# A graph layer on one core: a ring of five gather rounds, routing steps spread between edge rounds, and node blocks of 7, 8, 4, 3, 3 tiles

**Trace summary.** How to read it: one execution, slowest core, us unless ns; L and a number is a source line. 1 busy time by engine, 2 the same in 40 slices (tenths; PEclk the granted TensorE clock), 3 DMA queues, 4 the chain that set the end, 5 groups by cost and what they waited for, 6 DMA issues and landing times.

```text
span 915.8 us, 13582 instructions
## 1 busy us (share of the span) xinstructions
PE 636.4 (69%) x3567; PEld 487.6 (53%) x3568; DVE 366.2 (40%) x1354; ACT 205.7 (22%) x532; POOL 528.2 (58%) x576
## 2 busy tenths in 40 slices
PE   3797686753798775378879548887644897829970
PEld 2554365541576653157658336665523676718960
DVE  5613453254243335324325623332561321444554
ACT  3641000010122124012224102212400223432220
POOL 1066777737777724577754577774367740126754
PEclk9898788965699996579998679999767998879995
DMA  7352473325576513557643456653254641337964
GB/s 223 114 180 87 148 245 107 104 80 188 149 222 196 150 44 118 172 150 216 199 127 98 151 162 191 217 174 86 87 183 130 216 152 48 92 99 248 301 221 125
DMA packets 71809, 141.98 MB, mean 155 GB/s; under 512 B 13956, under 2 KB 33600, under 8 KB 71592
## 3 DMA queue, kind: packets, MB, share of 16 engines
q0 software_dynamic: 26448, 72.26, 27.5%
q1 hardware_dynamic: 32888, 57.53, 19.4%
q10 hardware_dynamic: 12384, 11.15, 3.5%
HBM read 120.14 MB, written 20.74 MB: 154 GB/s over the span
## 4 chain that ended last, share of the span: by engine, by line
PE 31%; POOL 29%; issue 16%; DVE 8%; DMA 7%; ACT 3%; PEld 2%; DVEq 1%; PEldq 1%; ACTq 1%; SPq 0%; POOLq 0%
POOL ring L658 25%; PE bank L1304 6%; PE bank L1459 6%; PE bank L1446 5%; POOL ue L689 4%; PE bank L1344 3%; DMA ue<-u_rows,tok_all 3%; PE bank L1352 2%; PE bank L1230 2%; DMA ring<-xn_rows,srct 2%; PE bank L1379 2%; PE bank L1370 1%; PE bank L1233 1%; PEld bank L1446 1%; DMA y_rows<-ye 1%
## 5 line engine op out<-in xcount | busy, mean ns | idle before, releaser
L658 POOL DMA_INDIRECT ring<-xn_rows,srct x416 | 396.1, 952 | 264.4 <-issue 128.4
L1304 PE MATMUL bank<-ring,onehot 128*64 128x256 f32 x832 | 136.2, 484 | 38.8 <-DMA ring<-xn_rows,srct 30.9
L1459 PE MATMUL bank<-w2e,hT 128*128 x568 | 149.3, 410 | 17.9 <-issue 12.2
L1446 PE MATMUL bank<-xfTe,shared 128*128 128x128 f32 x1136 | 152.4, 292 | 8.3 <-DVE xfTe L1145 8.1
L1446 PEld LDWEIGHTS bank<-xfTe,shared 128*128 128x128 f32 x1136 | 148.3, 208 | 13.7 <-DVE xfTe L1145 10.6
L950 DVE TENSOR_SCALAR onehot<-iotaP,rel,wt 128x64 f32<-128x64 f32 x416 | 100.2, 333 | 133.4 <-PE bank L1304 133.4
L841 ACT ACTIVATE hT<-bank,b1T 128x128 f32<-128x128 f32 x340 | 96.9, 368 | 243.9 <-PE bank L1446 229.8
L1145 DVE TENSOR_SCALAR xfTe<-bank,gammaT,betaT 128x128 f32<-128x128 f32 x170 | 62.0, 405 | 177.7 <-PE bank L1433 177.7
L689 POOL DMA_INDIRECT ue<-u_rows,tok_all x85 | 80.4, 946 | 91.1 <-PE bank L1433 39.8
L1459 PEld LDWEIGHTS bank<-w2e,hT 128*128 128x128 f32 x568 | 110.7, 205 | 38.6 <-issue 24.8
L1304 PEld LDWEIGHTS bank<-ring,onehot 128*64 128x64 f32 x832 | 69.5, 171 | 89.5 <-issue 40.1
(11 more groups left out here) (178 smaller groups left out, 502.5 us busy)
## 6 DMA issues: line engine op xcount, KB each, us to landing
shared<-in_W SPq DMA_DIRECT2D x71, 512.0 KB
y_rows<-ye ACTq DMA_DIRECT2D x85, 128.0 KB
ring<-xn_rows,srct POOLq DMA_INDIRECT x416
w2e<-in_W SPq DMA_DIRECT2D x1, 4096.0 KB, 17.1
xres<-in_x SPq DMA_DIRECT2D x5, 560.0 KB
xn_rows<-shared SPq DMA_DIRECT2D x5, 560.0 KB
u_rows<-shared SPq DMA_DIRECT2D x5, 560.0 KB
out<-xres SPq DMA_DIRECT2D x25, 112.0 KB
```

The costliest lines, as they stand in the source:

```text
L658: pool.indirect_dma_start(out=msg[:, r * RT + j, :], out_offset=None, in_=xn_rows, in_offset=bass.IndirectOffsetOnAxis(ap=at(j), axis=0)). ...
L1304: ins = pe.matmul(bank[6 + b][h * W:(h + 1) * W, 0:D], onehot[:, b * RT + h * G + j, :], msg[:, r * RT + h * G + j, :], start=(j == 0), st ...
L1446: ins = pe.matmul(bank[1 + k % 2][:, m * P:(m + 1) * P], w1s[:, k % S4, c, m * P:(m + 1) * P], xfTe[:, k % 2, c, :], start=(c == 0), stop= ...
L1459: ins = pe.matmul(bank[3][:, 0:D], hT[:, k % 2, m, :], w2e[:, bass.ds(e, 1), m, :].rearrange("p a d -> p (a d)"), start=(m == 0), stop=(m ...
```

**Starting point.**

| what | before |
|---|---|
| time, median of 3 | 918.11 us |
| the profiled execution | 917.69 us, span 915.8 us |
| PE busy | 636.4 us (69%) |
| POOL (GpSimd) busy | 528.2 us (58%) |
| DVE busy | 366.2 us (40%) |
| ACT busy | 205.7 us (22%) |
| granted TensorE clock, mean | 0.833 |
| DMA | 141.98 MB, mean 155 GB/s |
| chain that ended last | PE 31%, POOL 29%, issue 16% |

**Computes.**

```python
xn = layernorm(x)
msgs = edge_weight[:, None] * xn[src]
agg = segment_sum(msgs, dst, 3125)
h = (1 + eps) * xn + agg
gnn = relu(h @ w1 + b1) @ w2 + b2
# linear attention over all nodes, 8 heads of 32: k^T v / N, then q times it
p = einsum('bhnd,bhne->bhde', k, v) / seq_len
mix = einsum('bhnd,bhde->bhne', q, p) @ Wfc.T + bfc      # heads put side by side
x = x + gnn + mix
# mixture of 8 experts, top 2 by router logits
xf = layernorm(x) * gamma + beta            # the outer norm, then the block's own
w = softmax(top2(xf @ Wr + br))
y = sum_e w_e * (gelu(xf @ W1[e] + b1[e]) @ W2[e] + b2[e])    # 256 -> 512 -> 256
out = x + y
```

**Change tried.** The five blocks have 7, 8, 4, 3 and 3 tiles instead of five each, and each is again one chunk of expert work. The expert tiles per chunk become 21, 23, 15, 13, 13 instead of five times 17; both add up to 85. From round 14 on the ring has five slots: the two old ones and three in `xnT`, whose contents have been used up by then. GpSimd's gather stands two rounds ahead of the matmuls in the list of steps, as before. In a routing phase the steps are laid between five rounds and up to five expert tiles of the chunk before; ten of that chunk's tiles are kept for it. The Gram matmuls are taken out of the transpose loop and put into steps of their own, with the first edge rounds between them. `u` has one buffer of eight tiles instead of two of five. The return gathers of the first 19 node tiles are laid between the steps of the last routing, since there are now 20 pairs of slots for them instead of eight.

```diff
-BT = 5
-NB = NT // BT
+BLOCKS = (7, 8, 4, 3, 3)
+NB = len(BLOCKS)
+TILE0 = [sum(BLOCKS[:b]) for b in range(NB + 1)]
+BT = max(BLOCKS)
 RING = 2
+DEEP = 5
+LEAD = 2
+RA = 14
-READY = tuple(-(-(NG * (b0 + nb) // NB + 2) // PAIR) * PAIR for b0, nb in CHUNKS[:-1])
+READY = tuple(-(-(NG * t // NT + 2) // PAIR) * PAIR for t in FIRST[1:NCH])
+        late_msg = xnT[:].rearrange("p c n -> p (c n)")[:, 0:(DEEP - RING) * RT * D].rearrange("p (s d) -> p s d", d=D)
+        def msg_at(i):
+            return msg[:, i, :] if i < RING * RT else late_msg[:, i - RING * RT, :]
+        def slot_of(n):
+            return n % RING if n < RA else (n - RA) % DEEP
-        FR = RING * RT // 2
+        FR = DEEP * RT // 2
         PREFIX = []
+        for b in range(NB):
+            PREFIX += [("group", b), ("gram", b)]
         for n in range(1, MIX_STEPS + 1):
-            PREFIX += [("group", n - 1), ("mix", n)]
+            PREFIX += [("group", NB + n - 1), ("mix", n)]
+        def phase(c, fill, left):
+            out = []
+            def some(*kinds):
+                for other in kinds:
+                    if other:
+                        out.append(other.pop(0))
+            z, y, unit, logits, ranks, table = routing(c)
+            some(left)
+            out.append(z)
+            some(fill)
+            out.extend((y, unit))
+            some(left, fill, left)
+            out.append(logits)
+            some(left, fill)
+            out.append(ranks)
+            some(left, fill)
+            out.append(table)
+            some(fill)
+            return out + ahead(c, left)
-        EARLY = [("group", g) for g in range(G0, READY[0])]
+        KEEP = 10
+        EARLY = []
+        for n in range(R0, RA - 1):
+            EARLY.append(("round", n))
+            for _ in range(-(-(NT - 1) // (RA - 1 - R0))):
+                if mixrows:
+                    EARLY.append(mixrows.pop(0))
+        EARLY += [("round", n) for n in range(RA - 1, READY[0] // PAIR)]
         left = []
         for c in range(NCH - 1):
-            g = [("group", n) for n in range(READY[c], READY[c + 1] if c + 2 < NCH else NG)]
-            EARLY += between(routing(c), g, left)
-            EARLY += ahead(c, g, left)
+            fill = [("round", n) for n in range(READY[c] // PAIR, READY[c + 1] // PAIR if c + 2 < NCH else NR)]
+            EARLY += phase(c, fill, left)
             left = [("tile", n) for n in range(T0[c], T0[c + 1])]
-            while g:
-                EARLY += [g.pop(0), left.pop(0)]
+            now, turns = len(left) - KEEP, len(fill)
+            for n in range(turns):
+                EARLY.append(fill.pop(0))
+                for _ in range(now * (n + 1) // turns - now * n // turns):
+                    EARLY.append(left.pop(0))
+        fetches = [("fetch", t) for t in range(min(FR, FIRST[NCH - 2]))]
+        fetched, added = len(fetches), 0
+        TAIL = phase(NCH - 1, [], left) + [("tile", n) for n in range(T0[NCH - 1], T0[NCH])]
+        marks = [TAIL.index(item) for item in routing(NCH - 1)]
+        for at in reversed(marks):
+            n = len(fetches) * (marks.index(at)) // len(marks)
+            TAIL[at + 1:at + 1] = fetches[n:]
+            del fetches[n:]
             def gather(q, k):
-                r = k % RING
-                if k >= RING:
-                    pool.wait_ge(group_psum, round_no(q, k) - RING + 1)
+                r = slot_of(k)
+                if k >= RA + DEEP:
+                    pool.wait_ge(group_psum, round_no(q, k) - DEEP + 1)
                     pool.sem_inc(turn, 1)
+                elif r >= RING:
+                    pool.wait_ge(mixed_ready, NT)
+                elif k >= RING:
+                    pool.wait_ge(group_psum, k - RING + 1)
             def round_(q, k):
-                if not isinstance(q, int) or k + RING < NR:
-                    gather(q, k + RING)
+                if not isinstance(q, int) or k + LEAD < NR:
+                    gather(q, k + LEAD)
-                if b >= 2:
-                    dve.wait_ge(u_stored, (b - 1) * 32)
-                    dve.wait_ge(uT_psum, (b - 1) * BP)
+                if b >= 1:
+                    dve.wait_ge(u_stored, b * 32)
+                    dve.wait_ge(uT_psum, PAIR0[b])
```

More of the change, by code:

```diff
@@ L43 @@
 LN_EPS = 1e-5
-NCH = NB
-CHUNKS = tuple((b, 1) for b in range(NCH))
-MT = [(2 * TP * BT * nb + EX * (P - 1)) // P for _, nb in CHUNKS]
+CHUNKS = tuple((b, 1) for b in range(NB))
+NCH = len(CHUNKS)
+FIRST = [TILE0[b0] for b0, _ in CHUNKS] + [NT]
+COUNTED = [FIRST[c + 1] - FIRST[c] for c in range(NCH)]
+MT = [(2 * TP * n + EX * (P - 1)) // P for n in COUNTED]
 T0 = [sum(MT[:c]) for c in range(NCH + 1)]
 MTT = T0[NCH]
-READY = tuple(-(-(NG * (b0 + nb) // NB + 2) // PAIR) * PAIR for b0, nb in CHUNKS[:-1])
+READY = tuple(-(-(NG * t // NT + 2) // PAIR) * PAIR for t in FIRST[1:NCH])
 LN_EPS = 1e-5
@@ L245, in build @@
         sp_turn = sem("sp_turn")
-        msg_in = [sem(f"msg_in{r}") for r in range(RING)]
+        msg_in = [sem(f"msg_in{r}") for r in range(DEEP)]
         onehot_ready = sem("onehot_ready")
@@ L287, in build @@
         y_stored = [sem(f"y_stored{s}") for s in range(2)]
-        yback_in = [sem(f"yback_in{s}") for s in range(RING * RT // 2)]
+        yback_in = [sem(f"yback_in{s}") for s in range(DEEP * RT // 2)]
         res_ready = sem("res_ready")
@@ new lines, in uses_of, with block_of, rows_of, u_rows_of @@
+        def uses_of(n):
+            if n < RA:
+                return n // RING + 1
+            return (n - RA) // DEEP + 1 + (RA // RING if slot_of(n) < RING else 0)
+        def block_of(t):
+            return max(b for b in range(NB) if TILE0[b] <= t)
+        def rows_of(a, b):
+            return a[TILE0[b] * TP:TILE0[b + 1] * TP, :].rearrange("(p j) d -> p j d", j=BLOCKS[b])
+        def u_rows_of(c, b):
+            t = TILE0[b] - FIRST[c]
+            return u_rows[c].rearrange("(p j) d -> p j d", j=COUNTED[c])[:, t:t + BLOCKS[b], :]
@@ L311, in build @@
-        PAIRS = [(t, min(2, (b + 1) * BT - t)) for b in range(NB) for t in range(b * BT, (b + 1) * BT, 2)]
-        ZG = [[(t, min(4, (b0 + nb) * BT - t)) for t in range(b0 * BT, (b0 + nb) * BT, 4)] for b0, nb in CHUNKS]
+            b = block_of(t0)
+            j = t0 - TILE0[b]
+            return a[:, :, TILE0[b] * TP:TILE0[b + 1] * TP].rearrange("q c (p j) -> q c j p", j=BLOCKS[b])[:, :, j:j + nt, :]
+        PAIRS = [(t, min(2, TILE0[b + 1] - t)) for b in range(NB) for t in range(TILE0[b], TILE0[b + 1], 2)]
@@ L313, in build @@
+        PAIR0 = [sum((n + 1) // 2 for n in BLOCKS[:b]) for b in range(NB + 1)]
+        ZG = [[(t, min(4, FIRST[c + 1] - t)) for t in range(FIRST[c], FIRST[c + 1], 4)] for c in range(NCH)]
         ZC = [sum(len(z) for z in ZG[:c]) for c in range(NCH + 1)]
         CONSTS = 12
-        TPAIRS = [(t, min(2, (b + 1) * BT - t)) for b in range(NB) for t in range(b * BT, (b + 1) * BT, 2)]
-        BP = len(TPAIRS) // NB
-        UT, RANK, LOGIT, COUNT = 4, 4, 5, 5
+        UT, RANK, LOGIT, COUNT = 4, 5, 5, 5
@@ L319, in build @@
+        RANK0, LIST0, COUNT0 = 256, 64, 448
         EPS_STEP = 2
-        MIN_TILES = [-(-2 * nb * BT * TP // P) for _, nb in CHUNKS]
-        LN_DVE = 3
+        MIN_TILES = [-(-2 * n * TP // P) for n in COUNTED]
+        LN_DVE = tuple(n // 2 + n % 2 for n in BLOCKS)
         GA, WA = 3, 3
@@ L343, in routing @@
+        G0 = R0 * PAIR
+        for n in range(NB + MIX_STEPS, G0):
+            PREFIX += [("group", n), mixrows.pop(0)]
         def routing(c):
[L346 to L358, removed]
@@ L360, in ahead @@
-        def ahead(c, groups, left):
+            return [("z", c), ("route", c, 0), ("unit", c, 0), ("route", c, 1), ("route", c, 2), ("table", c)]
+        def ahead(c, left):
             out = []
             for j in range(GA):
[L364 to L370, removed]
-            return out + [("head", c)]
+                for _ in range(max(1, len(left) - (GA - 1 - j)) if left else 0):
+                    out.append(left.pop(0))
+                out += [("weights", c, j), ("row", c, j)]
+            return out + [("head", c)]
@@ L381, in chunk_of_node_tile @@
         def chunk_of_node_tile(t):
-            return max(c for c in range(NCH) if CHUNKS[c][0] * BT <= t)
+            return max(c for c in range(NCH) if FIRST[c] <= t)
         def tiles(c):
@@ L431, in build @@
[L431 to L436, removed]
+                if item[0] == "round" and item[1] - 1 > done:
+                    done = item[1] - 1
+                    out.append(("settle", done))
+            return out
+        PREFIX = settled([("round", i[1] // PAIR) if i[0] == "group" else i
+                          for i in PREFIX if i[0] != "group" or i[1] % PAIR == PAIR - 1], -1)
@@ L437, in build @@
+        EARLY = settled(EARLY, R0 - 2) + [("settle", NR - 1)]
+        R1 = RA + DEEP
+        turns = (NR - LEAD - R1) // (2 * DEEP)
+        LATE = [("mixrow", t) for t in range(G0 - NB - MIX_STEPS, NT)]
```

(126 more changed lines are left out.)

205 lines of the change are left out of this document (87 added, 118 removed).

**Effect.** Run time went down by 4.4%.

| what | before | after |
|---|---|---|
| time, median | 916.66 us (4 runs, 912.85 to 918.78) | 875.95 us (4 runs, 873.80 to 876.35) |
| ratio to before | 1 | 0.9556 (95% interval 0.9517 to 0.9594) |
| span of the profiled execution | 915.8 us | 872.0 us |
| last edge gather issued | 736.6 us | 688.2 us |
| from there to the end | 179.2 us | 183.8 us |

The kernel became faster by 4.4%. The last edge gather comes 48 us sooner, and the work behind it takes 5 us longer.

What follows compares the result with a forecast made beforehand. GpSimd's gathers were taken to pace the kernel from 80 to 737 us, with TensorE becoming the limit after round 33. The sum was 918 - 75 + 35 - 16 - 8 + 8 = 862 us, range 832 to 893.

Steps and rivals of the forecast that it cites:

- GpSimd as the pace until the last edge gather: From 80 to 737 us GpSimd's gathers pace the kernel, 1.21 us each, except in the routings of the first four chunks.
- The waits that go: In the first four routings, about 75 of GpSimd's 96 us of waits for edge matmuls go; last edge gather near 660 us.
- what TensorE takes back: After round 33, some 59 used expert tiles at 3.8 us each make TensorE the limit: 35 us taken back.
- The tail: Last chunk shrinks by 16 us, return gathers leaving the final 24 us save 8, kept fourth-chunk tiles cost 8.
- the 8 us for the kept tiles: In the tail, tiles of the fourth chunk kept for it add 8 us.
- The order of the steps: Five rounds spread over each routing, with five slots from round 14, remove about 75 of 96 us of waits.
- The uneven blocks: Large blocks move tiles behind the last rounds, 35 us back; the last chunk's three node tiles instead of five save 16.
- the blocks of seven and eight serialise TensorE to 930 us: Rival: after round 33 their routing serialises TensorE and saved gathers only pile up, about 930 us; slower given 0.05.

**Why the prediction held, and where its terms were off.**

**The cause of the gain.** The kernel went from 917 to 876 us because the ring, the buffer into which GpSimd gathers the messages of the edges, got deeper. In the kernel before, with two slots, GpSimd could not gather a round until TensorE had used the round two before it, and so it stood still in the routings, 96.2 us in all; after the change this wait is 15.1 us. With the five slots put into the old kernel alone it took 862.8 us, 53 us less than before; with the five slots left in place but GpSimd held to two rounds ahead, the otherwise whole change took 950.5 us, 35 us more than before. So the depth brings more than the whole gain, and the rest, taken together, costs: the ring alone is 13 us faster than the full change.

**GpSimd as the pace until the last edge gather: right.** That gathers fill 30.25 of 40 us at full rate and fall short in the routings was the right place to look. The 1.21 us per gather are slightly low: they divide 40 us by 33 instructions, of which one is cut by the edge of the window, and the gathers stand 1.25 us apart. Nothing in the sum uses it.

**The waits that go, and what TensorE takes back: both sizes near, the place of the second wrong.** The prediction had about 75 of the 96 us go, which would have brought the last edge gather to 660 us, and took 35 us back because TensorE becomes the limit once the expert tiles of the large blocks pile up. The slot waits fell by 81 us. But the last edge gather came at 688 us, since the taking back happened ahead of it: GpSimd issues the token gathers of the expert tiles too, in the order of its list, and from 480 us to the last edge gather it waited 41.0 us before them until TensorE had transposed earlier tiles. Before the change it had waited for those transposes only behind the last edge gather. The two terms together were 40 us; these two waits together gave 40 us (81.1 less 41.0), and the last edge gather came 48 us sooner. Another 4 us are a first gather at 40.4 instead of 44.4 us, and two token gathers fewer, at 1.25 us each, stand ahead of the last edge gather. The large blocks are only part of the reason for the taking back: with five even blocks in the changed kernel the same wait was 25.6 us.

**The tail: wrong.** The work behind the last edge gather was to lose 16 us in the last chunk and 8 us of return gathers, and to gain 8 us for tiles of the fourth chunk that are kept for it: 16 us shorter in sum. It became 5 us longer, 183.8 against 179.2 us. TensorE has 6 us less to do in it (114.3 against 120.3 us) and idles 11 us more (69.5 against 59.0).

- The last chunk's stretch shrank by 18 us (68.8 to 50.6), as forecast.
- The stretch between the last edge gather and the last chunk grew by 24 us (87.6 to 111.7) instead of 8. TensorE transposes 24 tiles behind the last edge gather in both kernels: before 9 and then 15, after 14 and then 10. The five tiles that the last chunk no longer has stand ahead of it, since the steps leave no edge round for the fourth chunk's tiles: all five rounds that are left go into its own routing, and its tiles follow. Part of that routing comes behind the last edge gather as well: the fourth chunk's token table is ready at 704.6 us, 16 us after that gather, where before it was ready at 675.1 us, 61 us ahead of it. TensorE waits 6.5 us for VectorE on the way to this table, and 8.8 us for token rows behind it. So the 24 us are 12.6 us of TensorE work and 11.5 us more of its idle time. A small last chunk does not shorten the tail if the chunk before it is kept for the tail. This is the step that failed: the 8 us for the kept tiles counted neither how many of them there are nor the routing that comes with them, and the stretch that holds both grew by 24 us.
- The final stretch, from the last expert store to the end, hardly moved, 22.8 to 21.5 us, although ten return gathers became six. It is in large part a chain whose links do not depend on how many node tiles there are: the landing of the last expert store (2.6 us before, 2.2 and 1.7 us after), a return gather (0.95 us and 2.7 us to land), and two additions of 0.5 us. The early return gathers did help, but elsewhere: with them laid between the last chunk's tiles instead, the kernel took 883.3 us, 7 us more.

**The order of the steps: not priced.** The prediction counted the five rounds spread over each routing as part of the cure. On even blocks the new order (with the Gram steps, the single `u` buffer and the early return gathers, which were not tried apart there) costs 34 us with two slots (949 against 915 us) and 8 us with five (871 against 863 us), the latter just at the limit of what was measured. The old order had three rounds in a routing, and one more slot was enough for them: with a ring of three slots the old kernel took 865.0 us. Five rounds and five slots keep GpSimd busier in a routing, but they bring the gathers forward and put tiles behind them. On even blocks the new order issued its last edge gather 10 us sooner than the old one with the same ring, with 19 us more of TensorE work left.

**The uneven blocks: no gain seen.** With five blocks of five and all else changed the kernel took 870.7 us against 876.0; the intervals overlap. They balance two things: the last edge gather comes 10 us sooner with even blocks (678.7 us), and the stretch behind it is 11 us longer (194.9 us). The strongest way to the other side, that the blocks of seven and eight serialise TensorE to 930 us, did not come.

**Net.** 40 us were predicted up to the tail (75 less 35) and 16 us for the tail, 56 together; measured in the profiled executions, 48 us and minus 5 us, 44 together. 862 us was forecast, 876 measured: the missing 14 us are the tail's 21 us, less 8 us more in front (the rest is rounding and the difference between profiled runs and medians). That the time lies well inside the range owes something to these two misses having opposite signs.

**A long link in the tail that is no delay.** The chain of waits of the changed kernel has, in its last chunk, a weight load that lands 6.8 us after its issue (start us, length us, what), and the waits view of TensorE has its price (us in total, times, longest):

```profile
816.42 6.80 DMA shared<-in_W
...
823.36 2.02 PE bank L1508 x16
```

```profile
PE bank L1508 <- DMA shared<-in_W: 0.8, 1, 0.8
```

SyncE issues both the stores of finished rows and the expert weights, in the order of its list, and the change lays the stores of two node tiles ahead of a weight load, where before it was one. It looks as if the stores held up TensorE for 12 us. They did not: from 811.2 to 823.4 us TensorE was busy 11.4 of 12.2 us with other tiles, and the load cost it 0.8 us.

**What stays open.** The ring alone and the full change issue the last edge gather at the same time (688.8 and 688.2 us). Behind it the ring alone needs 175.4 us and the full change 183.8 us, with 117.0 and 114.3 us of TensorE work. The 8 us between them there are idle time of TensorE: 11 us more of it in the full change (69.5 against 58.4 us), less 3 us of work. That the fourth chunk's late routing causes it is read from the trace and was not tried in a kernel of its own; nor was the rest of the 13 us between the medians.

**What to carry to other kernels.**

When an engine that paces a kernel waits for a buffer, ask what stands next in its list: deepening the buffer removes that wait, and the next item's wait can take its place, here 41 us for the 83 us removed. Add slots one at a time; in the old order one more gave nearly all that three more gave (50 of 53 us). Judge a new order or new block sizes by the work that is left when the pacing engine is done, not by when it is done, and try the structural part (here the ring) alone before the reordering that comes with it. Before you blame a long link of the chain, read what it cost the engine: a load of 6.8 us cost 0.8 us here.

**What the runs showed of the hardware.**

An indirect DMA of 128 rows of 1 KB costs GpSimd 0.95 us and 0.30 us of issue, wherever its rows go: 949 ns in the mean into the ring and 965 ns into the spent `xnT`. The data land later: in the changed kernel 2.8 us in the median from issue to landing for those of the ring. The Trainium skill's page "Perfetto Trace Analysis", in "DMA Instruction — SWDGE (GPSIMD)", says that the end of such a row is the end of the writing of descriptors, not that of the movement; the trace agrees with its 0.95 and 2.8 us. The gathers here are thus limited by GpSimd's 1.25 us per DMA, whereas DMA itself had room: its engines were busy 63% from 120 to 160 us and 36% from 200 to 240 us, with GpSimd at the same rate (30.30 and 30.25 us busy of 40).

TensorE was granted full speed (1.00, 2.4 GHz) in the stretch in which it had no idle time at all, 520 to 560 us, and 0.74 on average, between its two levels of 1.2 and 2.4 GHz, from 120 to 160 us, where it was busy 25 of 40 us and waited 13.9 us for gathers. But it had 1.00 also in the first 40 us of the changed kernel, busy 11.4 us of them, so the busy share of a window does not by itself give its clock. What the clock is worth here no run separates.
